# Two-layer attention kernel: the low part of the row maxima by one-port VectorE reductions, and the x part of g and h of the last block added by a second product on TensorE

**Trace summary.** How to read it: one execution, slowest core, us unless ns; L and a number is a source line. 1 busy time by engine, 2 the same in 40 slices (tenths; PEclk the granted TensorE clock), 3 DMA queues, 4 the chain that set the end, 5 groups by cost and what they waited for, 6 DMA issues and landing times.

```text
span 644.8 us, 7619 instructions; the slowest of 8 cores (638.7 to 644.8 us)
## 1 busy us (share of the span) xinstructions
PE 601.5 (93%) x2447; PEld 424.4 (66%) x2447; DVE 478.5 (74%) x762; ACT 514.5 (80%) x1081; POOL 455.5 (71%) x330
## 2 busy tenths in 40 slices
PE   7999899999989999998999999999988999797996
PEld 4776667677758767775867776777655665464552
DVE  1986887988777788677788786477588887787553
ACT  2988889998889998879989888867698877386561
POOL 2276786873738777776878765866788899699480
PEclk9985999999999999999999999999999999899897
DMA  8900000000000000000000000000000000000001
GB/s 236 321 18 1 0 2 0 1 1 1 0 2 0 2 1 1 1 1 0 2 1 1 1 1 0 2 2 0 1 1 1 1 1 11 23 2 16 17 20 45
DMA packets 4999, 11.82 MB, mean 18 GB/s; under 512 B 800, under 2 KB 1120, under 8 KB 4448
## 3 DMA queue, kind: packets, MB, share of 16 engines
q1 hardware_dynamic: 4960, 11.34, 5.5%
HBM read 9.24 MB, written 2.10 MB: 18 GB/s over the span
## 4 chain that ended last, share of the span: by engine, by line
PE 68%; DVE 15%; ACT 11%; issue 4%; DMA 1%; SPq 0%; ACTq 0%
PE mx L505 11%; PE st L533 8%; PE acc_own L553 8%; PE acc_own L554 7%; PE acc_own L555 7%; DVE negmax L947 7%; ACT mx L781 4%; PE acc L568 4%; PE acc L569 4%; PE acc L645 3%; PE acc L646 2%; DVE p_hi L977 2%; DVE nm_cols L961 2%; ACT e_t L815 2%; PE acc L642 2%
## 5 line engine op out<-in xcount | busy, mean ns | idle before, releaser
L446 POOL TENSOR_TENSOR p_lo<-e_t,p_hi 128x512 fp32r<-128x512 f32 x227 | 290.3, 1295 | 122.5 <-DVE p_hi L977 77.2
L947 DVE TENSOR_REDUCE negmax<-mx 128x1 f32<-128x512 f32 x368 | 249.5, 687 | 104.3 <-PE mx L505 102.9
L781 ACT ACTIVATE mx<-mx,negmax 128x512 f32<-128x512 f32 x240 | 160.4, 668 | 40.1 <-DVE negmax L947 36.7
L815 ACT ACTIVATE e_t<-st 128x512 f32<-128x512 f32 x256 | 154.0, 603 | 19.8 <-PE st L533 18.8
L505 PE MATMUL mx<-k_stack,q_stack 96*128 96x512 f32 x368 | 153.7, 426 | 13.8 <-ACT mx L781 12.1
L452 POOL TENSOR_TENSOR p_lo<-e,p_hi 128x1024 fp32r<-128x1024 f32 x51 | 120.9, 2404 | 23.5 <-ACT p_hi L852 13.7
L977 DVE TENSOR_REDUCE p_hi<-e_t 128x512 fp32r<-128x512 f32 x159 | 107.3, 676 | 2.0 <-ACT e_t L815 2.0
L533 PE MATMUL st<-q_stack,k_stack 98*128 98x512 f32 x256 | 104.7, 411 | 3.5 <-ACT e_t L815 2.9
L505 PEld LDWEIGHTS mx<-k_stack,q_stack 96*128 96x128 f32 x368 | 70.3, 191 | 56.7 <-ACT mx L781 29.6
L553 PE MATMUL acc_own<-p_hi,xt_hi 128*128 128x512 f32 x256 | 106.5, 416 | 1.0 <-DVE y L1000 1.0
L554 PE MATMUL acc_own<-p_hi,xt_lo 128*128 128x512 f32 x256 | 101.8, 398 | 0.0
(11 more groups left out here) (130 smaller groups left out, 721.5 us busy)
## 6 DMA issues: line engine op xcount, KB each, us to landing
xt_raw<-in_xt SPq DMA_DIRECT2D x4, 1024.0 KB, 18.2
x_own<-in_x SPq DMA_DIRECT2D x4, 512.0 KB, 10.2
x_oth<-in_x SPq DMA_DIRECT2D x4, 512.0 KB, 10.5
out<-y SPq DMA_DIRECT2D x8, 256.0 KB, 2.4
w_vn_sb<-in_w_vn SPq DMA_DIRECT2D x1, 256.0 KB, 4.9
w_v_sb<-in_w_v SPq DMA_DIRECT2D x1, 256.0 KB, 17.2
w_all_sb<-in_w_all SPq DMA_DIRECT2D x1, 160.0 KB, 2.8
w_fgh_sb<-in_w_fgh SPq DMA_DIRECT2D x1, 96.0 KB, 6.1
```

The source lines that it names most:

```text
L446: eng.tensor_tensor(p_lo[:, t % RING, :], e_t[:, t % RING, :], p_hi[:, t % RING, :].bitcast(F32), ALU.subtract).then_inc(lo_ok["pool"], 1)
L781: eng.activation(row_bank(k), row_bank(k), ACT.Exp, bias=negmax[:, kind, s, c:c + 1], accum_out=lpart[:, kind, s, c:c + 1]).then_inc(rowsu ...
L815: eng.activation(e_t[:, t % RING, :], st[:, t % 2, :], ACT.Exp).then_inc(exp_ok, 1)
L947: eng.tensor_reduce(negmax[:, maxima_of(unit), s, c:c + 1], row_bank(k), AX.X, ALU.max, negate=True)\
```

**Starting point.**

| | before |
|---|---|
| time, median of 3 runs | 647.7 us (647.07 to 692.36) |
| time of the profiled execution | 646.63 us |
| its span, slowest core | 644.8 us (all cores 638.7 to 644.8) |
| granted TensorE clock, mean of the core | 0.973 |
| PE busy | 601.5 us (93%) |
| ACT busy | 514.5 us (80%) |
| DVE busy | 478.5 us (74%) |
| POOL busy | 455.5 us (71%) |

**Computes.**

```python
def layer0(x, q_weight, k_weight, v_weight, gamma):      # x: b, 256, n
    q = einsum('dc,bcn->bdn', q_weight, x)
    k = einsum('dc,bcn->bdn', k_weight, x)
    v = einsum('oc,bcn->bon', v_weight, x)
    attn = softmax(einsum('bdi,bdj->bij', q, k), axis=-1)
    return gamma * einsum('bcj,bij->bci', v, attn) + x

def layer1(x, wf, bf, wg, bg, wh, bh, wv, bv, gamma):
    f, g, h = (einsum('bcn,oc->bon', x, w) + b[:, None] for w, b in ((wf, bf), (wg, bg), (wh, bh)))
    attn = softmax(einsum('bcq,bck->bqk', f, g), axis=-1)
    x0 = einsum('bck,bqk->bcq', h, attn)
    return (einsum('bcn,oc->bon', x0, wv) + bv[:, None]) * gamma + x
```

**Change tried.** The low part of the maximum was one `tensor_tensor` subtraction that reads two operands from SBUF. Now it takes two `tensor_reduce` operations, each with one input: the high part is negated into a second column beside the whole, and the two columns are summed. The semaphore of the steps counts 4 instead of 3. `nm_cols` is now fp32, so the products with zeros at the start are fp32 too; there are 2 of them instead of 7. In the last block, VectorE no longer adds `gh0`; `fold1` multiplies it by the fold matrix as a first product into the same PSUM bank.

```diff
-        nm = sb("nm", [P, 2, SUB])
-        nm_again = sb("nm_again", [P, SUB])[:, :]
+        nm_parts = sb("nm_parts", [P, 2, SUB, 2])
+        again_parts = sb("again_parts", [P, SUB, 2])
...
-        nm_cols = sb("nm_cols", [P, 2, SUB, KROWS], F32R)
+        nm_cols = sb("nm_cols", [P, 2, SUB, KROWS])
...
             def turn_max(unit):
...
-                eng.wait_ge(nm_step[kind], 3 * (idx + 1))
+                eng.wait_ge(nm_step[kind], 4 * (idx + 1))
...
             def fold1(unit):
                 take_aux(h_rows_ok, stacked(unit), fg_ok, fg_steps(stacked(unit)))
-                eng.wait_ge(gsum_ok, 2 * (unit - NOWN + 1))
-                eng.matmul(aux[0:3 * D, 0, :], fold[:, :], y[:, 0, :], start=True, stop=True).then_inc(fgh_psum, 1)
+                eng.wait_ge(gsum_ok, 2 * (unit - NOWN + 1) - (unit == NBLK - 1))
+                if unit == NBLK - 1:
+                    eng.matmul(aux[0:3 * D, 0, :], fold[0:2 * D, :], gh0[:, at(unit - NOWN)], start=True, stop=False)
+                eng.matmul(aux[0:3 * D, 0, :], fold[:, :], y[:, 0, :], start=(unit < NBLK - 1), stop=True)\
+                   .then_inc(fgh_psum, 1)
...
-            for _ in range(7):
+            for _ in range(2):
                 eng.matmul(mx[:, 0, :], zeros[:, 0:P], zeros, start=True, stop=True)
...
             def maximum(unit):
...
-                eng.tensor_reduce(to, negmax[:, maxima_of(unit), :, 0:over], AX.X, ALU.min).then_inc(nm_step[kind], 1)
-                eng.wait_ge(nm_step[kind], 3 * idx + 1)
-                single_port_copy(hi, whole).then_inc(nm_step[kind], 1)
-                eng.wait_ge(nm_step[kind], 3 * idx + 2)
-                eng.tensor_tensor(lo, whole, hi.bitcast(F32), ALU.subtract).then_inc(nm_step[kind], 1)
+                eng.tensor_reduce(parts[:, :, 0], negmax[:, maxima_of(unit), :, 0:over], AX.X, ALU.min)\
+                   .then_inc(nm_step[kind], 1)
+                eng.wait_ge(nm_step[kind], 4 * idx + 1)
+                single_port_copy(hi.bitcast(F32R), whole).then_inc(nm_step[kind], 1)
+                eng.wait_ge(nm_step[kind], 4 * idx + 2)
+                eng.tensor_reduce(minus_hi, hi, AX.X, ALU.max, negate=True).then_inc(nm_step[kind], 1)
+                eng.wait_ge(nm_step[kind], 4 * idx + 3)
+                eng.tensor_reduce(lo, parts, AX.X, ALU.add).then_inc(nm_step[kind], 1)
...
             def take_sums(unit):
...
-                    eng.wait_ge(gsum_ok, 2 * idx + 1)
-                    eng.tensor_tensor(y[0:2 * D, 0, :], y[0:2 * D, 0, :], gh0[:, at(unit - NOWN)], ALU.add)\
-                       .then_inc(gsum_ok, 1)
+                    if unit < NBLK - 1:
+                        eng.wait_ge(gsum_ok, 2 * idx + 1)
+                        eng.tensor_tensor(y[0:2 * D, 0, :], y[0:2 * D, 0, :], gh0[:, at(unit - NOWN)], ALU.add)\
+                           .then_inc(gsum_ok, 1)
```

More of the change, by code:

```diff
@@ L510, in turn_max @@
                 take_aux(max_rows[kind], idx + 1)
-                eng.wait_ge(nm_step[kind], 3 * (idx + 1))
+                eng.wait_ge(nm_step[kind], 4 * (idx + 1))
                 for s in range(SUB):
-                    mm = eng.transpose(aux[0:KROWS, 0, s * P:(s + 1) * P], nm_cols[:, kind, s, :].bitcast(F32),
+                    mm = eng.transpose(aux[0:KROWS, 0, s * P:(s + 1) * P], nm_cols[:, kind, s, :],
                                        ident[:, :])
@@ L785, in weights @@
                 kind, idx = kind_of(unit)
-                eng.wait_ge(nm_step[kind], 3 * idx + 1)
+                eng.wait_ge(nm_step[kind], 4 * idx + 1)
                 for s in range(SUB):
                     ins = eng.activation(wgt[:, kind, s, :], negmax[:, kind, s, :], ACT.Exp, scale=-1.0,
-                                         bias=nm[:, kind, s:s + 1])
+                                         bias=nm_parts[:, kind, s, 0:1])
                 ins.then_inc(wgt_ok[kind], 1)
@@ L951, in maximum @@
                 kind, idx = kind_of(unit)
-                to = nm_again if unit == AGAIN else nm[:, kind, :]
-                whole = to.rearrange("p (s a) -> p s a", a=1)
+                parts = again_parts[:, :, :] if unit == AGAIN else nm_parts[:, kind, :, :]
+                whole, minus_hi = parts[:, :, 0:1], parts[:, :, 1:2]
                 hi, lo = nm_cols[:, kind, :, STACK:STACK + 1], nm_cols[:, kind, :, STACK + 1:KROWS]
@@ L956, in maximum @@
                 eng.wait_ge(rowmax_ok, last_row(unit) + 1)
-                eng.tensor_reduce(to, negmax[:, maxima_of(unit), :, 0:over], AX.X, ALU.min).then_inc(nm_step[kind], 1)
-                eng.wait_ge(nm_step[kind], 3 * idx + 1)
-                single_port_copy(hi, whole).then_inc(nm_step[kind], 1)
-                eng.wait_ge(nm_step[kind], 3 * idx + 2)
-                eng.tensor_tensor(lo, whole, hi.bitcast(F32), ALU.subtract).then_inc(nm_step[kind], 1)
+                eng.tensor_reduce(parts[:, :, 0], negmax[:, maxima_of(unit), :, 0:over], AX.X, ALU.min)\
+                   .then_inc(nm_step[kind], 1)
+                eng.wait_ge(nm_step[kind], 4 * idx + 1)
+                single_port_copy(hi.bitcast(F32R), whole).then_inc(nm_step[kind], 1)
[3 more added lines that the diff above has]
+                eng.tensor_reduce(lo, parts, AX.X, ALU.add).then_inc(nm_step[kind], 1)
                 if unit == AGAIN:
-                    eng.tensor_tensor(lower[:, :], nm_again, nm[:, kind, :], ALU.subtract).then_inc(lower_ok, 1)
+                    eng.tensor_tensor(lower[:, :], again_parts[:, :, 0], nm_parts[:, kind, :, 0], ALU.subtract).then_inc(lower_ok, 1)
             def factor(unit):
@@ L1076, in _ @@
                       "finish1": lambda u: finish(u, 1)}
-            eng.memset(nm_cols[:, :, :, :].bitcast(F32), 0.0).then_inc(zeroed, 1)
+            eng.memset(nm_cols[:, :, :, :], 0.0).then_inc(zeroed, 1)
             eng.memset(h_st[:, :, 2 * D:HW].bitcast(F32), 1.0).then_inc(zeroed, 1)
```

**Predicted.** The prediction took TensorE (93% busy) to bound the kernel, so only shortening its idle stretches counts. Its terms summed as 647.7 - 10.5 - 1.5 + 2 = 637.7 us; predicted 638 us, range 634 to 643.5.

**Outcome.** The kernel now needs 1.7% less time.

The changed kernel takes 636.32 us (median, 635.88 to 636.51) beside 647.07 us: the ratio is 0.9831, with an interval of 0.9818 to 0.9843, or 10.8 us. Some executions of one and the same kernel are longer, with a lower granted clock on one die or both, and times and ratios here leave them out (of the kernel before, one of 692.36 us). The profiled execution took 636.51 us (646.63 before), its span is 634.7 us.

A forecast was written before the change was run, and what follows sets the result against it.

The forecast's parts named there:

- GpSimd as the reason of the wait: Layer 1 maxima: VectorE's 4-column subtraction, 4.43 us at 550 us against 0.16 us for such a reduction, waits for GpSimd.
- The size of the two stalls: Layer 1: two stalls of about 3.8 us, roughly 1.5 us half clock behind each; 10 to 11 us.
- What GpSimd gives back: Late layer 1: GpSimd, 2.4 us per large low part, used the stall to catch up; some 2 us of gain returns.
- the slower kernel that the prediction named: GpSimd sets layer 1's pace, both stalls move to its low parts, fold product and reductions add: about 649.5 us.
- What the other eleven give: The other eleven or so subtractions, mostly about 1 us and overlapping TensorE's work: 1 us gained.
- The fold part: Last block: 1.54 us addition leaves the path, a second fold product of about 1.07 us comes on: 0.5 us gained.
- the zero products: At the start: fewer, wider zero products end before the first load is there and are worth nothing.

**Why the prediction was right, and where two of its steps missed.**

**The main cause.** The gain is the removal of two stalls of TensorE in layer 1. In the kernel before, VectorE's two-input subtraction on 4 columns took 4.43 us at 550 us and 4.37 us at 592 us, because GpSimd was running its own two-input subtractions without a break. The turn of the maxima on TensorE waited for VectorE both times, 7.7 us in total, and then ran at half clock for a while. The change replaced that subtraction by two reductions with one input each. In the changed kernel this wait is gone, and the stretch from the first store to the last, which holds both stalls, fell on core 1 from 95.0 to 83.8 us; the kernel gained 10.8 us. With the reductions in only the last two of the 13 maxima that stretch was 84.6 us, as it was with all 13 changed and the fold part left out (84.7 us). With the reductions in only the other eleven, the kernel gained nothing (ratio 0.9992, 0.9979 to 1.0006).

**GpSimd as the reason of the wait: right.** The prediction read VectorE's long subtraction as waiting for GpSimd. With GpSimd's subtractions of layer 1 cut to 16 columns the same VectorE instruction took 0.17 us and the kernel 634.25 us. With them cut into halves, the work staying the same, it took 6.83 and 6.43 us, each time until 0.03 us after the end of GpSimd's unbroken run, and the kernel took 656.6 us. The Trainium skill, page "SBUF — State Buffer", section "Who interferes with whom", says that a VectorE instruction with two SBUF inputs contends with a GpSimd instruction that reads SBUF and that `tensor_reduce` on trn2 never does; by that rule, the trace agrees (0.16 us for every one of the new reductions, beside the same GpSimd load). The same page, section "Terms", has the shared ports held for the full instruction while the loser blocks, which alone would end the wait with the GpSimd instruction that runs. Here the measurement decides, and it says more: the wait went on over the next instruction, and with the halves over five more.

**The size of the two stalls: right.** The prediction counted 3.8 us of idle time and 1.5 us of half clock for each, 10.5 us in all. From the first store to the last, TensorE's idle time fell on core 1 from 12.3 to 4.7 us and its busy time, for the same 307 products, from 82.7 to 79.2 us. That is 11.2 us. With the fold part left out it is 10.4 us; the other 0.8 us lies in the last 5 us before the last store, where the clock falls to half in both and fell later in the changed kernel. What sets that moment wasn't tried, and cores of one and the same kernel differ in it by as much.

**What GpSimd gives back: wrong.** The prediction took off 2 us, since GpSimd, slowest of the others late in layer 1, was thought to have used TensorE's stall to catch up. Nothing measurable came back. TensorE's weight loads waited 1.5 us for GpSimd's low parts from 540 us on, both before and after; what shrank was GpSimd's own idle time in front of its large subtractions, from 23.5 to 12.8 us. GpSimd was not behind: in the changed kernel its run ended at 555.48 us, and it then waited 1.01 us for a high part from VectorE. The first product behind the maxima reads `e` whole and needs no low part. So the slower kernel that the prediction named, in which GpSimd sets the pace of layer 1 and both stalls only move, is ruled out too.

**What the other eleven give: mis-sized.** The subtractions of the eleven other maxima were put at 1 us. In the run with the eleven alone changed they gave nothing that can be measured. Four of them took only 0.17 us to begin with, and in layer 0 TensorE waited for two, 0.8 us together; those waits went. But from the first scaling of `acc_own` to the last, which spans most of layer 0, it was 309.0 to 309.1 us before, and after 308.7 to 308.8 us on the five cores whose clock stayed full and about 310 us on the other three, the slowest core among them. At the subtraction near 506 us the wait only moved on: the low part fell from 1.31 to 0.16 us and the next two-input operation rose from 0.15 to 1.01 us. The eleven aren't worthless in every company, though: with the last two changed as well, the kernel takes 637.07 us, and 640.5 us without them.

**The fold part: right.** In the last block of layer 0 an addition on VectorE gave way to a second product on TensorE, and 0.5 us was predicted. From the start of VectorE's scaling of the sum to the first product of layer 1 it is 2.93 us after and 3.47 us before. With the fold part undone the kernel took 637.07 us (635.51 to 638.35), which can't be told from 636.3; the 0.5 us rests on the traces.

The sum came out at 637.7 us and the measurement at 636.3. That they lie so near is luck in part: 2 us that were to come back did not, 0.8 us more was gained at the very end, and the 1 us expected of the eleven wasn't gained on the slowest core.

**What stays open.** With only the last two maxima changed the kernel took 640.5 us and not 637. The missing 3 us lie in stretches at half clock before 500 us, which came again with a third zero product at the start. The kernel before, with the same operations there, mostly has none. It differs from all kernels with the reductions in the zero products (seven in fp32r, not two or three in fp32) and in the type of `nm_cols`, which no run changed alone. Over layer 0, 27 of the 40 cores in those kernels took 309.8 us or more, against 1 of 24 in the three kernels without (the kernel before and the two with GpSimd's work changed). So the zero products, which the prediction put at nothing, may cost up to 1 us, and the eleven may be worth as much; what sets the stretches wasn't found.

**What to carry to other kernels.**

When a tiny VectorE instruction shows a long time, look at what GpSimd does until the moment it ends. If both read two SBUF operands, rewrite the small one with single-input operations: two reductions of 0.16 us replaced up to 4.4 us. Count first the places where the engine that bounds the kernel waits; here two repairs of thirteen gave nearly all of the gain, and the other eleven by themselves nothing. Shorter GpSimd operations didn't help here, where they followed one another without a gap: cut into halves they made the kernel 9.5 us slower.

**What the runs showed of the hardware that I had not expected.**

- VectorE's two-input operation mostly didn't get in at the boundary of GpSimd's instructions. It ended with the whole run of them: 4.43 us over parts of two operations of 2.4 us, 6.83 us over six of about 1.2 us. It did get in at a boundary in some cases: on one core before, the second subtraction took 1.99 us while GpSimd went on for 2.3 us more, and with only the eleven others changed that happened on seven cores. In the kernel before and the one with the eleven changed, the eight that got in had started 1.91 to 1.97 us before the end of the GpSimd operation that ran, and the 24 that were held over the next one 1.98 to 2.19 us before it. That is no general rule: with the halves they started 0.2 to 0.7 us before an end and were held all the same.
- The operation right behind, which reads one operand from PSUM and one or more from SBUF, took 0.74 us beside the same GpSimd load, so it wasn't held.
- The same stretch of idle time on TensorE (about 1.8 us of 4) was followed by full clock in one kernel and by half clock (0.50) for about 7 us in another, at a cost of 2.6 us. A stall of about 3.8 us was followed by half clock both times in the kernel before.
